# Delta-rule scan with its state summed in PSUM and its tiles kept as rows

### Which function is being tuned?

```python
def step(S, ch):
    Q, K, V, bt = ch
    Kb, Vb = K * bt, V * bt
    A = eye + tril(einsum('bhcd,bhed->bhce', Kb, K), -1)
    T = solve_triangular(A, I, lower=True)
    W, U = T @ Kb, T @ Vb
    St = S.swapaxes(-1, -2)
    mid = U - W @ St
    O = Q @ St + einsum('bhcd,bhed->bhce', Q, K) * M @ mid
    S_new = S + mid.swapaxes(-1, -2) @ K
    return (S_new, O)
...
o = o * rsqrt(mean(o * o, axis=-1) + EPS) * rms_w
o = o.reshape(B, L, P) @ Wo
```

### Which lines change?

- The state is no longer an SBUF tile that VectorE adds to and transposes. The turned state is accumulated by TensorE in a PSUM bank over all steps, and ScalarE copies it to SBUF at each step.
- The stationary and moving operands of the products change places: residue and output come out as rows, so that the residue needs no transpose on VectorE. `v` is therefore turned in the project stage (`turn_v`), and the finish stage reads the output without turning it (`turn_o` goes).
- A step has five sets of 32-column products per half instead of three (two of 64, one of 32 columns).
- Grams are made three groups ahead, with three buffers of `lower` and `tinv`; 15 columns of a group's inverse (before 11) are eliminated two groups ahead, four places in each step.
- The zero products go, without a bank of their own, onto parts of banks in use (six a step, before seven).

```diff
+                def turn_v(t, u):
+                    dve.wait_ge(v_weighed, t + 1)
+                    dve.transpose(v_rows[u][:, :], v_cols[:, :]).then_inc(out_ready, 1)
...
-        HALF = 11
+        HALF = 15
...
-        ALONE_AT = {1: 3, 2: 1, 5: 3, 6: 1, 7: 1}
-        TAKE_AT = {1: 0, 3: 1, 5: 2, 7: 3}
-        PAIRS_AT = {9: 4, 10: 1, 11: 1, 13: 4, 14: 1}
...
-        GRAM_PLACES = {0: (0,), 1: (1,), 2: (2,), 3: (3,)}
+        GRAM_AT = {1: (0,), 2: (1, 2), 3: (3,)}
...
+                def stay_awake(bank, times):
                     for _ in range(times):
-                        pe.matmul(ps_idle[:, :], idle_in[:, 0:P], idle_in[:, :], start=True, stop=True)
+                        pe.matmul(bank[:, :, :].rearrange("p a d -> p (a d)"), idle_in[:, 0:P], idle_in[:, :],
+                                  start=False, stop=True, skip_group_check=True)
+                def products(h, c, out, stationary, moving, start):
+                    for b in range(HB):
+                        n = (HB * h + b) * CG + c
+                        for rows in heads():
+                            mm = pe.matmul(out[rows, b, :], stationary[rows, n, :], moving[rows, b, :],
+                                           start=start and b == 0, stop=b == HB - 1, skip_group_check=True)
+                    return mm
                 def scan(g):
+                    kq, rows_k, inverse = kq_in[g % 4], ak[g % 4], tt[g % 2]
                     for c in range(CG):
...
+                            products(h, c, ps_r[h], kq[:, 0, :, :], ST[h], True)\
+                                .then_inc(read_k, 1)
+                        for h in range(2):
+                            if not first:
                                 wait_before_product(pe, passed, o_copied, at[h] - 1)
+                            products(h, c, ps_o[h], kq[:, 1, :, :], ST[h], True)\
+                                .then_inc(read_q, 1)
+                        if not first:
+                            stay_awake(ps_st[1], 3)
+                        if g + 3 < GROUPS and c in GRAM_AT:
+                            gram(g + 3, GRAM_AT[c])
...
                         for h in range(2):
                             wait_before_product(pe, passed, r_ready, at[h] + 1)
+                            products(h, c, ps_m[h], inverse, r[h], True)\
+                                .then_inc(mid_done, 1)
+                        if not first:
+                            stay_awake(ps_st[1], 1)
                         for h in range(2):
                             wait_before_product(pe, passed, mid_ready, at[h] + 1)
+                            products(h, c, ps_st[h], rows_k[:, 1, :, :], mid[h],
+                                     first).then_inc(st_done, 1)
+                        for h in range(2):
+                            products(h, c, ps_o[h], rows_k[:, 0, :, :], mid[h], False)\
+                                .then_inc(out_done, 1)
+                        stay_awake(ps_rm[1], 2)
...
                         for h in range(2):
+                            act.wait_ge(st_done, at[h] + 1)
+                            act.wait_ge(read_q, at[h] + 1)
+                            act.activation(ST[h][:, :, :], ps_st[h][:, 0:HB, :], ACT.Copy).then_inc(st_ready, 1)
...
-                    dve.tensor_tensor(rT[h][:, :, :], v, ps_s[h][:, :, 0:32], ALU.subtract).then_inc(rt_ready, 1)
-                    dve.wait_ge(rt_ready, at + 1)
-                    dve.transpose(r[h][:, :, :].rearrange("p b v -> p (b v)"),
-                                  rT[h][:, :, :].rearrange("p b c -> p (b c)")).then_inc(r_ready, 1)
-
-                def update(g, c, h):
...
-                    dve.tensor_tensor(S[h][:, :, :], S[h][:, :, :], ps_s[h][:, :, 64:96], ALU.add)\
-                       .then_inc(s_added, 1)
-                    dve.wait_ge(s_added, at + 1)
-                    dve.transpose(ST[h][:, :, :].rearrange("p b v -> p (b v)"),
-                                  S[h][:, :, :].rearrange("p b d -> p (b d)")).then_inc(st_ready, 1)
+                    dve.tensor_tensor(r[h][:, :, :], v, ps_r[h], ALU.subtract).then_inc(r_ready, 1)
...
                 def scan(g):
+                    for c in range(CG):
+                        for h in range(2):
+                            residue(g, c, h)
+                        if late < GROUPS:
+                            for i in range(4):
+                                if soon < GROUPS and 4 * c + i < HALF:
+                                    eliminate((late, next(second)), (soon, next(first)))
+                                else:
+                                    eliminate((late, next(second)))
+                        if next_gram < GROUPS and c in GRAM_AT:
+                            for quarter in GRAM_AT[c]:
+                                take_gram(next_gram, quarter)
+                    if next_gram < GROUPS:
+                        turn_gram(next_gram)
                     if late < GROUPS:
                         turn_t(late)
...
-                def turn_o(t, u):
...
-                    dve.transpose(rows[:, :], o_in[u][:, :]).then_inc(turned, 1)
```

More of the change, by code:

```diff
@@ L1383, in project_pass @@
         kb_out, q_out = [sb(f"kb_out{i}", [P, TILE]) for i in range(2)], [sb(f"q_out{i}", [P, TILE]) for i in range(2)]
-        v_out = [sb(f"v_out{i}", [P, TILE]) for i in range(2)]
+        v_cols, v_rows = sb("v_cols", [P, TILE]), [sb(f"v_rows{i}", [P, TILE]) for i in range(2)]
+        v_weighed = sem("v_weighed")
         ps_n = ctx.enter_context(nc.psum_tensor("prj_n", [P, TILE], F32))
@@ L1686, in delta_pass @@
         lt = sb("lt", [P, CH, NCH])
-        lower = [sb(f"lower{i}", [P, CH, CH]) for i in range(2)]
-        tinv = [sb(f"tinv{i}", [P, CH, CH]) for i in range(2)]
+        lower = [sb(f"lower{i}", [P, CH, CH]) for i in range(3)]
+        tinv = [sb(f"tinv{i}", [P, CH, CH]) for i in range(3)]
         prod = [sb(f"solve_prod{i}", [P, CH, CH]) for i in range(2)]
@@ L1692, in delta_pass @@
         o_buf = [sb(f"o_buf{i}", [P, NCH, CH]) for i in range(2)]
-        S = [sb(f"S{h}", [P, HB, HD]) for h in range(2)]
         ST = [sb(f"ST{h}", [P, HB, HD]) for h in range(2)]
-        rT = [sb(f"rT{h}", [P, HB, CH]) for h in range(2)]
-        r = [sb(f"r{h}", [P, HB, CH]) for h in range(2)]
+        r = [sb(f"r{h}", [P, HB, HD]) for h in range(2)]
         mid = [sb(f"mid{h}", [P, HB, HD]) for h in range(2)]
         ps_g = [ps(f"dl_g{i}", [P, 8, 2, CH]) for i in range(2)]
-        ps_s = [ps(f"dl_s{h}", [P, HB, 128]) for h in range(2)]
-        ps_m = [ps(f"dl_m{h}", [P, HB, CH]) for h in range(2)]
-        idle_in, ps_idle, idle_set = sb("idle_in", [P, 512], BF16), ps("dl_idle", [P, 512]), sem("idle_set")
+        ps_rm = [ps(f"dl_rm{h}", [P, 4 * HB, HD]) for h in range(2)]
+        ps_r = [ps_rm[h][:, 0:HB, :] for h in range(2)]
+        ps_m = [ps_rm[h][:, HB:2 * HB, :] for h in range(2)]
+        ps_o = [ps(f"dl_o{h}", [P, 4 * HB, HD]) for h in range(2)]
+        ps_st = [ps(f"dl_st{h}", [P, 4 * HB, HD]) for h in range(2)]
         k_loaded, v_loaded = [sem(f"dl_k_loaded{i}") for i in range(2)], [sem(f"dl_v_loaded{i}") for i in range(2)]
+        kr_loaded = [sem(f"dl_kr_loaded{i}") for i in range(2)]
         grammed, gram_taken, lt_copied = sem("grammed"), sem("gram_taken"), sem("lt_copied")
@@ L1706, in delta_pass @@
         t_ready, zeroed, passed = sem("t_ready"), sem("dl_zeroed"), sem("dl_passed")
-        read_s, rt_ready, r_ready = sem("read_s"), sem("rt_ready"), sem("r_ready")
-        mid_done, mid_ready, out_done = sem("mid_done"), sem("mid_ready"), sem("out_done")
-        s_added, st_ready, o_copied, o_stored = sem("s_added"), sem("st_ready"), sem("o_copied"), [sem(f"o_stored{i}") for i in range(2)]
+        read_k, read_q, r_ready = sem("read_k"), sem("read_q"), sem("r_ready")
+        mid_done, mid_ready, st_done, out_done = sem("mid_done"), sem("mid_ready"), sem("st_done"), sem("out_done")
+        st_ready, o_copied, o_stored = sem("st_ready"), sem("o_copied"), [sem(f"o_stored{i}") for i in range(2)]
+        idle_in, idle_set = sb("idle_in", [P, 512], BF16), sem("idle_set")
         eye, eye_filled = sb("eye", [P, CH, CH]), sem("eye_filled")
@@ L1712, in delta_pass @@
         QUARTERS = 4
-        HALF = 11
+        HALF = 15
         SOLVE = 2 * (CH - 1)
-        ALONE_AT = {1: 3, 2: 1, 5: 3, 6: 1, 7: 1}
-        TAKE_AT = {1: 0, 3: 1, 5: 2, 7: 3}
-        PAIRS_AT = {9: 4, 10: 1, 11: 1, 13: 4, 14: 1}
-        LAST_AT = {k: (3, 1, 1)[k % 4 - 1] for k in range(16) if k % 4}
-        GRAM_PLACES = {0: (0,), 1: (1,), 2: (2,), 3: (3,)}
+        GRAM_AT = {1: (0,), 2: (1, 2), 3: (3,)}
         def heads():
@@ L1760, in _ @@
                 load_k(2)
+                load_k(3)
                 for g in range(GROUPS):
@@ L1763, in _ @@
                         load_v(g + 1)
-                    if g + 3 < GROUPS:
-                        load_k(g + 3)
+                    if g + 4 < GROUPS:
```

(133 more changed lines are left out.)

37 lines of the change are left out of this document (17 added, 20 removed).

### What does the profiler show before the change?

How to read it: one execution, slowest core, us unless ns; L and a number is a source line. 1 busy time by engine, 2 the same in 40 slices (tenths; PEclk the granted TensorE clock), 3 DMA queues, 4 the chain that set the end, 5 groups by cost and what they waited for, 6 DMA issues and landing times. The chain is left out here.

```text
span 1549.1 us, 37784 instructions
## 1 busy us (share of the span) xinstructions
PE 1319.9 (85%) x13575; PEld 997.3 (64%) x13575; DVE 1302.1 (84%) x2872; ACT 890.2 (57%) x1651; POOL 183.1 (12%) x114
## 2 busy tenths in 40 slices
PE   4899979999999999999969997437777776788887
PEld 3676656777777777777758886424454444566666
DVE  7776469999999999999969997288777882999996
ACT  3664258777777777777858885111111211666674
POOL 3340001100000000000032222000000000221121
PEclk9899999999999999999979999569878999899998
DMA  9000024334444444444405555602222001011110
GB/s 243 4 1 2 8 68 119 120 117 122 122 119 122 119 122 120 120 119 115 125 24 145 155 154 156 252 23 85 85 85 85 31 31 64 28 62 61 61 61 21
DMA packets 122266, 142.31 MB, mean 92 GB/s; under 512 B 8768, under 2 KB 78752, under 8 KB 121120
## 3 DMA queue, kind: packets, MB, share of 16 engines
q1 hardware_dynamic: 118720, 135.50, 29.7%
q10 hardware_dynamic: 3424, 5.10, 0.9%
HBM read 106.49 MB, written 34.08 MB: 91 GB/s over the span
## 5 line engine op out<-in xcount | busy, mean ns | idle before, releaser
L1225 ACT ACTIVATE glu_a<-moe_a,b1s 128x512 f32<-128x512 f32 x256 | 176.7, 690 | 120.2 <-DVE a_lo L1302 66.9
L1278 DVE TENSOR_TENSOR glu_a<-glu_a,gate_row 128x512 f32<-128x512 f32 x256 | 176.0, 688 | 0.0
L1123 PE MATMUL moe_a<-x_hi,w_hi 128*128 128x512 f32 x256 | 129.3, 505 | 5.2 <-DVE w_lo L1287 5.2
L1302 DVE TENSOR_TENSOR a_lo<-glu_a,a_hi 128x512 fp32r<-128x512 f32 x192 | 131.9, 687 | 0.7 <-PE moe_y L1153 0.7
L1201 ACT ACTIVATE a_hi<-glu_a 128x512 fp32r<-128x512 f32 x192 | 120.6, 628 | 2.2 <-DVE glu_a L1278 2.0
L1270 DVE SCALAR_TENSOR_TENSOR glu_a<-glu_a,keyT 128x512 f32<-128x512 f32 x128 | 101.0, 789 | 0.1
L1125 PE MATMUL moe_a<-x_hi,w_lo 128*128 128x512 f32 x256 | 100.7, 393 | 0.0
L1124 PE MATMUL moe_a<-x_lo,w_hi 128*128 128x512 f32 x256 | 100.6, 393 | 0.0
L1125 PE MATMUL moe_b<-x_hi,w_lo 128*128 128x512 f32 x256 | 100.2, 391 | 0.0
L1124 PE MATMUL moe_b<-x_lo,w_hi 128*128 128x512 f32 x256 | 100.2, 391 | 0.0
L1123 PE MATMUL moe_b<-x_hi,w_hi 128*128 128x512 f32 x256 | 100.1, 391 | 0.0
(11 more groups left out here) (282 smaller groups left out, 3437.7 us busy)
## 6 DMA issues: line engine op xcount, KB each, us to landing
gate_row<-gate_scratch SPq DMA_DIRECT2D x256, 256.0 KB, 3.3
kq_in<-kq_scratch SPq DMA_DIRECT2D x8, 1024.0 KB, 7.6
acc<-in_L_attn_inputs SPq DMA_DIRECT2D x8, 512.0 KB, 7.0
kq_scratch<-q_out SPq DMA_DIRECT2D x16, 256.0 KB, 2.3
xq_scratch<-qT SPq DMA_DIRECT2D x16, 256.0 KB, 2.1
v_scratch<-v_out SPq DMA_DIRECT2D x16, 256.0 KB, 2.4
k_scratch<-k_out SPq DMA_DIRECT2D x16, 256.0 KB, 2.8
k_rows_scratch<-k_rows SPq DMA_DIRECT2D x16, 256.0 KB, 3.2
```

What stands on the lines that cost most here:

```text
L1123: pe.matmul(bank[:, :], w1_hi[:, e, s, :], hi, start=True, stop=False)
L1225: act.activation(glu_a[e % 4][:, :], ps_a[u][:, :], ACT.Gelu_apprx_sigmoid, bias=w["b1"][:, 0, e:e + 1]).then_inc(a_glu, 1)
L1278: dve.tensor_tensor(a, a, gate_row[e % 4][:, :], ALU.mult).then_inc(weighted, 1)
L1302: dve.tensor_tensor(a_lo[i % 2][:, :], glu_a[e % 4][:, :], a_hi[i % 3][:, :], ALU.subtract)\
```

### What were the times without the change?

| what | value |
|---|---|
| measured time, median of 3 (lowest to highest) | 1541.93 us (1538.6 to 1547.38) |
| profiled execution: its time, span | 1551.13 us, 1549.1 us |
| TensorE clock granted, mean | 0.934 of full speed |
| busy: TensorE, VectorE, ScalarE | 1319.9, 1302.1, 890.2 us (85, 84, 57%) |
| project stage, window of 191 us from 774 to 965: TensorE, VectorE, ScalarE busy | 173.46, 161.82, 138.51 us |
| delta stage, 35 us from 1045 to 1080: TensorE, VectorE, ScalarE busy | 25.06, 29.08, 7.37 us |
| delta stage, 35 us from 1115 to 1150 | 27.20, 26.78, 6.79 us |
| finish stage, 229 us from 1320 to 1549 | 184.18, 209.52, 146.32 us |

### What was predicted before the run?

TensorE's loop was taken to bound the delta stage: 0.3 us a step gained, about 10 us in 32 steps, unless issue gaps ate it, with costs outside the scan cancelling. Forecast 1535 us, range 1500 to 1572.

### Did it help?

The kernel now needs 5.5% more time.

| | before | after |
|---|---|---|
| median, us (lowest to highest, 4 runs each) | 1540.31 (1538.6 to 1547.38) | 1626.82 (1624.99 to 1629.74) |
| ratio to before, 95% interval | 1 | 1.0554 (1.0516 to 1.0592) |
| profiled execution, span | 1549.1 | 1628.0 |
| TensorE clock granted, mean | 0.934 | 0.884 |
| first to last product with the inverse (31 steps) | 1029.9 to 1299.3: 269.4 | 1032.6 to 1385.4: 352.8 |

A forecast was written before the change was run, and what follows sets the result against it.

The forecast's parts named there:

- TensorE's loop bounds the step, not VectorE's sum of work: Delta stage: TensorE's loop sets the 8.75 us step, 7.1 us of it products; its work grows some 0.4 us.
- The waits for VectorE, 0.7 us a step, go: Delta stage: six small VectorE operations per step go, so TensorE's 0.7 us of waits for VectorE should nearly vanish.
- If the issue time stays 1.5 us, or grows by half the growth of the matmuls: Delta stage, TensorE's "issue" idle time: if unchanged, the step gains 0.3 us; half of matmul growth adds 0.3 us.
- The rival named as the strongest: Delta stage: issue gaps grow fully with matmuls, 1.5 to 2.2 us; step 0.4 us worse, 1560 us; no separate chance.
- Before the first step +5, project stage +9, finish stage -11, these cancel: Outside the scan: gram and eliminations ahead cost 5 us, transposes moved to project cost 9, finish saves 11; they cancel.

The follow-up runs named there:

- the burst: Changed kernel with two bursts on TensorE behind the scan; the first, 1280 bf16 products of 32 rows by 32 columns without waits, took 35 us; kernel 1739.76 us.
- the burst of wide products: Second burst of that same execution behind the changed kernel's scan: 640 products of 128 rows by 256 columns without waits; 71.6 us, no idle time.

### Why was the prediction wrong?

The forecast was 1535 us, 1572 at the most; measured were 1626.8.

**The main cause.** The scan after the change runs as fast as TensorE's instructions arrive, and the change has nearly 50% more of them. They come in packets of 16.4 KB on the queue q8, each 256 instructions, one in 3.75 us in the median (eight in ten within 3.46 to 4.40). A step of the scan had three sets of 32 fp32 products; each product is two recorded weight loads and two recorded products, so a set for both halves is 128 instructions, and with gram and zero products (products of zeros that keep the engine active) a step had about 494. Five sets make it 732: 2.86 blocks of 256 instead of 1.93. At 3.75 us a block that is 10.7 us a step, and measured were 11.4, against 8.7 before. The packets that start within 31 steps show it in every kernel:

| kernel | 31 steps, us | packets | us for one |
|---|---|---|---|
| before | 269.4 | 61 | 4.42 |
| after | 352.8 | 90 | 3.92 |
| before, each wide product split in two | 363.8 | 91 | 4.00 |
| after, twice the zero products | 363.5 | 92 | 3.95 |
| after, 64 small products more in each step | 411.7 | 105 | 3.92 |
| after, the two output sets cut to one product per half | 247.7 | 61 | 4.06 |

The four that have more instructions than the kernel before differ in their work, but hardly in the time for a packet, 3.92 to 4.00 us. Splitting the wide products of the kernel before in two, with nothing else changed, brought the same slowdown and more: 1647.6 us beside 1551.4. 64 tiny zero products more in each step of the changed kernel cost 1.8 to 1.9 us each step, for 0.61 us of work and half a block of instructions. 1280 such products in a row, with no wait, were executed in runs of 128, each run 1.22 us long and beginning 3.5 to 4.0 us after the one before.

The Trainium skill, Runtime: NRT & Kernel Launch, section Instruction fetch mechanics, states that the fetch works in blocks of 16 KiB or 256 instructions, and of its cost: "The cost of crossing a 16 KiB boundary is one DMA tail-bump, mostly hidden." The block's size agrees (1.95 MB / 119 packets, runs of 128 pairs). That the cost is hidden does not: with products of 32 by 32 it was 2.3 to 2.8 us per block in the burst, and here the measurement decides.

**Step by step.**

- "TensorE's loop bounds the step, not VectorE's sum of work": right as to the engine, but what bounds it was taken for its execution. In the prediction the execution had 7.1 us of 8.75, and it was to grow by 0.4 us. It grew by 0.9: TensorE's groups after the change, from 1045 to 1345 us, are busy 208.8 us in 26 steps, 8.0 us each. The five narrow sets took 5.3 us where 4.55 was forecast, at a lower clock. That is not what the step costs: with twice the zero products and the clock at 0.84 a product of 32 columns fell from 236 to 191 ns (medians of the set with the inverse), and the scan got no shorter.
- "The waits for VectorE, 0.7 us a step, go": right. Of TensorE's idle time from 1045 to 1345 us none is put down to VectorE. It brought next to nothing, since TensorE then waited for its next block instead. Only with as few instructions as before, the two output sets being cut to one product each (which leaves the output out), did it show: 247.7 us for 31 steps against 269.4 before. Part of these 22 us may be the output's products themselves.
- "If the issue time stays 1.5 us, or grows by half the growth of the matmuls": this is the step that failed, and the term that was mis-sized. It was taken as a tax in proportion to the number of products, at most 0.7 us more a step. It was 3.9 us a step, 2.4 more. (Half of the growth from 245 to 368 products is also 0.37 us and not the 0.3 of the sum; that changes little.) Idle time that a supply leaves is no such tax: in the burst of wide products, which took 14 us for 256 instructions, there was none, while in the scan after the change all further instructions cost 3.75 / 256 = 14.6 ns each, whatever they do (14.8 for the 64 small products added, 14.1 for the output sets taken away). The kernel before was already close, with a block each 4.5 us in the mean where 3.75 was the pace after. The rival named as the strongest, 1560 us, named the right quantity, the number of TensorE's instructions, but gave it 0.7 us a step, under a third of the 2.4 measured.
- "Before the first step +5, project stage +9, finish stage -11, these cancel": about right in sum, +3 forecast and -4.5 measured, but not term by term. VectorE was busy 8.2 us more in the window of the project stage (774 to 965 us), as forecast, yet to the first product with the inverse it all came to +2.7 us instead of +14; at the end it was -7.2.

**What is not the cause.** The granted clock in the scan was 0.80 to 0.95 before and 0.60 to 0.72 after, in stretches of 35 us. That looks like a cause and is none: with twice the zero products the clock was 0.84 from 1045 to 1255 us, and the kernel took 1641.6 us, ratio 1.0592 against 1.0554 without. At the start of the scan, from 1010 to 1045 us, the clock was low in both kernels (0.65 and 0.55); before, with TensorE busy 24 to 28 us in 35, it then rose to between 0.80 and 0.95, and after the change, with TensorE busy 20 to 24 us in 35, it stayed low. That this follows from the standing still fits the run with twice the zero products, but was not tested by itself. And the blocks of instructions are as far apart at either level, 1.2 or 2.4 GHz: in the scan after the change 3.75 us in the median where the granted clock between two packets was under 0.75 (59 distances), 3.75 where it was above (28). Nor is it a fixed price of each product: in the burst of small products they start 8 ns apart within a run, and the time goes between the runs. Nor is it the placing of VectorE's work, which is the same in the split kernel as before. By the count of instructions alone the split kernel, which has 18 a step more in the scan than the changed one (750 against 732, since six of its eight grams lie in the scan and not five, and it has one more zero product), should take 31 x 18 / 256 x 3.75 = 8 us longer there; it takes 9 to 11 (363.8 against 352.8, or 354.9 in an execution of the same scan on the chip of the split kernel). So while the supply sets the pace, VectorE's relief is worth some 1 to 3 us, no more than the difference between two profiled executions.

What stays open is what makes up the 3.5 us and more between two blocks. The packets themselves take about 1 us in the trace, and TensorE's gaps of over 1 us in the middle of a set end 2.2 to 2.9 us after a packet's start; nothing here tells why the next block isn't asked for sooner.

### What carries over to other kernels?

Count TensorE's instructions, not only its columns: in these traces a weight load and a product are two, an fp32 product of 32 by 32 is four, and unrolled code of such small tiles was bound by 256 instructions per 3.75 us or so. Before splitting a product in narrower ones to save another engine a transpose, see in the profile how often the instruction queue's packets come. Here they came every 4.5 us in the mean before the change, and that was close enough for nearly every product added to cost its share of a block: splitting products of 64 columns in twice 32 cost 94 us in the scan, and relieving VectorE was worth 22 us at most. Gaps named "issue" in the middle of a run of like products are the sign.

### What did the runs show of the hardware that was not expected?

- 256 instructions of TensorE take 3.5 to 4.0 us to come even when nothing else moves on the DMA engines: 1280 products of 32 by 32 with 12.3 us of work took 35 us, at a granted clock of 0.50 throughout. For products of 128 rows by 256 columns (71.6 us for 640, 14 us per 256 instructions) there was no gap.
- Six more zero products of 512 columns a step, 186 in all, cost 9 to 11 us in the scan instead of some 63 (0.34 us busy for one): most of them fit in gaps that are there anyway, and the granted clock in the scan rose with them, from between 0.60 and 0.72 to 0.84.
- Once their instructions are there, pairs of a load and a product of 32 by 32 in bf16 start 8 ns apart, 128 pairs in 1.22 us, at a granted clock of 0.50.
- After TensorE had waited 20 us for its data before the first gram of the changed kernel, it executed 154 loads and 154 products and then stood 1.8 us in the middle of a set: in 20 us no more than that had been laid up for it.
